# One more edge block of the next node tile merged into the node step, and the last exponential moved ahead of the norms

**Profile.** One profiled execution on the slowest core, in us unless ns is written; L12 is line 12 of the kernel. 1 busy time (PEld: TensorE's weight loads), 2 busy tenths in 40 slices (PEclk: granted clock), 3 DMA queues, 4 the chain that ended last, 5 costly groups with the idle time before them and its releaser, 6 DMA issues. The chain is left out here.

```text
span 3618.9 us, 81624 instructions
## 1 busy us (share of the span) xinstructions
PE 2809.4 (78%) x16239; PEld 2348.1 (65%) x16240; DVE 2476.4 (68%) x7565; ACT 1878.5 (52%) x5859; POOL 1980.3 (55%) x1965
## 2 busy tenths in 40 slices
PE   0577889999999999999999983766677777787850
PEld 0466777777777877878787772655555565566640
DVE  7466666666666666666666654777777777777766
ACT  2233444555555555555555542666666666666643
POOL 3677655444443433333333324777777777777752
PEclk9999999999999999999999995999999999989885
DMA  8999977766666655555555552333333333343433
GB/s 281 249 259 245 220 190 185 178 165 160 159 154 152 154 137 141 132 136 130 131 138 130 132 102 73 101 100 99 99 101 103 101 103 102 102 105 103 106 97 122
DMA packets 392307, 513.29 MB, mean 142 GB/s; under 512 B 141126, under 2 KB 207436, under 8 KB 392268
## 3 DMA queue, kind: packets, MB, share of 16 engines
q0 software_dynamic: 183168, 377.48, 41.6%
q1 hardware_dynamic: 177996, 106.55, 11.8%
q10 hardware_dynamic: 31104, 28.83, 2.6%
HBM read 478.59 MB, written 34.05 MB: 142 GB/s over the span
## 5 line engine op out<-in xcount | busy, mean ns | idle before, releaser
L706 POOL DMA_INDIRECT xg<-x_parts,idx x952 | 931.0, 978 | 1130.8 <-DMA idx<-in_srcT 885.7
L1414 POOL DMA_INDIRECT sums<-wh_table,gidx x960 | 984.2, 1025 | 306.2 <-issue 285.5
L1562 PE MATMUL ps_att<-sums,hits_r 128*128 128x260 f32 x1870 | 511.8, 407 | 0.0
L1456 ACT ACTIVATE sums<-sums 128x64 f32<-128x64 f32 x1880 | 487.9, 337 | 6.1
L1127 DVE SCALAR_TENSOR_TENSOR hid_low<-ps_hid,hid_high 128x512 fp32r<-128x512 f32 x461 | 316.3, 686 | 194.8 <-ACT hid_high L934 193.2
L934 ACT ACTIVATE hid_high<-ps_hid 128x512 fp32r<-128x512 f32 x461 | 273.0, 592 | 281.5 <-PE ps_hid L740 279.5
L738 PE MATMUL ps_hid<-ee_whl,ea_high 128*128 128x256 f32 x922 | 269.0, 313 | 145.1 <-DVE ea_low L1120 103.6
L1562 PEld LDWEIGHTS ps_att<-sums,hits_r 128*128 128x128 f32 x1870 | 353.1, 205 | 41.3
L754 PE MATMUL ps_sum<-xg,edge_hits 128*128 x920 | 285.8, 311 | 110.1 <-DVE edge_hits L1135 101.4
L800 PE MATMUL ps_w<-w_high,a_high 128*128 128x512 f32 x784 | 332.4, 424 | 1.3 <-DVE a_low L1175 0.8
L802 PE MATMUL ps_w<-w_high,a_low 128*128 128x512 f32 x784 | 310.1, 396 | 0.0
(11 more groups left out here) (222 smaller groups left out, 6671.8 us busy)
## 6 DMA issues: line engine op xcount, KB each, us to landing
ea<-in_eaT SPq DMA_DIRECT2D x476, 128.0 KB
sums<-wh_table,gidx POOLq DMA_INDIRECT x960
xg<-x_parts,idx POOLq DMA_INDIRECT x952, 3.5
arena<-in_x ACTq DMA_DIRECT2D x98, 128.0 KB, 2.1
wh_table<-arena ACTq DMA_DIRECT2D x49, 130.0 KB, 2.2
staged<-in_x SPq DMA_DIRECT2D x7, 896.0 KB, 11.2
x_parts<-x_high SPq DMA_DIRECT2D x7, 896.0 KB, 9.0
x_rows<-arena ACTq DMA_DIRECT2D x49, 128.0 KB, 3.4
```

What stands on the lines that cost most here:

```text
L706: g.indirect_dma_start(xg[:, BLOCK * u + k, :], None, e["x_parts"].bitcast(F32R), bass.IndirectOffsetOnAxis(ap=idx[u][:, k:k + 1], axis=0) ...
L1414: g.indirect_dma_start(rows_by_slot[:, GROUP * u + k, :], None, e["table"], bass.IndirectOffsetOnAxis(ap=idx[u][:, k:k + 1], axis=0)).then ...
L1456: ins = a.activation(row[:, 0:C], row[:, 0:C], ACT.Copy, scale=row[:, C:GROW])
L1562: mm = t.matmul(ps_sum[p % 2][:, :, :], hits[:, at, :], whg[:, at, :, :], start=(k == 0), stop=(k == GROUP - 1))
```

**Timings so far.**

| what | value |
|---|---|
| time, median of 3 (lowest to highest) | 3614.05 us (3613.07 to 3618.82) |
| the profiled execution, its span | 3621.26 us, 3618.9 us |
| TensorE (PE) busy | 2809.4 us, 78% |
| VectorE (DVE) busy | 2476.4 us, 68% |
| ScalarE (ACT) busy | 1878.5 us, 52% |
| GpSimd (POOL) busy | 1980.3 us, 55% |
| mean DMA rate | 142 GB/s |

**Task.**

```python
# layer 0: edge MLP, sum by destination, node MLP with norms
e = relu(ea @ ee_w1 + ee_b1) @ ee_w2 + ee_b2            # ea: 100000 x 64, plus self loops
agg = segment_sum(x[src] + e, dst)
h = (1 + eps) * x + agg
h = relu(ln(h @ w1 + b1)); h = relu(ln(h @ w2 + b2))    # width 1024
x = layernorm(x + relu(ln(x + h @ w3 + b3)))
# layer 1: graph attention, 4 heads of 64
Wh = x @ W.T
alpha = segment_softmax(leaky_relu(a_src.Wh[src] + a_dst.Wh[dst]), dst)
x = layernorm(x + elu(segment_sum(alpha * Wh[src], dst)))
# dst = int(6250 * uniform ** 2): the first node tiles have many edges, the last ones few
```

**Change tried.**

`AHEAD_BLOCKS` goes from 2 to 3. The third block's pairs go into the body, and the pairs that were there move: on TensorE between the two halves of the second layer's first output half, between its later pieces, and between the halves of the `w3` product; on ScalarE and VectorE to places that answer to these. The loop may now run once from block 3, and the plan's least number of blocks for a node tile becomes four. In `output_norm` VectorE no longer makes the negative part; ScalarE makes it as two steps (relu of the negated value, then the exponential of its negative), and does so for the next batch before it norms this one.

```diff
-AHEAD_BLOCKS = 2
+AHEAD_BLOCKS = 3
@@ Pairs.loop
-        return self.eng.Fori(AHEAD_BLOCKS, self.eng.snap(self.left, min_val=AHEAD_BLOCKS + 1, max_val=EDGE_TILES))
+        return self.eng.Fori(AHEAD_BLOCKS, self.eng.snap(self.left, min_val=AHEAD_BLOCKS, max_val=EDGE_TILES))
@@ edges_and_nodes, TensorE body
-                    for n in range(2):
-                        pe.wait_ge(a1_lo[n], t + 1)
-                        mm = exact_product(ps_w[0], a1_terms, w2_terms, half(0), range(KH // 2 * n, KH // 2 * (n + 1)), KH)
-                    mm.then_inc(a2_mm[0], 1)
+                    pe.wait_ge(a1_lo[0], t + 1)
+                    exact_product(ps_w[0], a1_terms, w2_terms, half(0), range(0, KH // 2), KH)
                 if follows(i):
                     pair(1)
+                if runs(i, 2):
+                    pe.wait_ge(a1_lo[1], i - 1)
+                    exact_product(ps_w[0], a1_terms, w2_terms, half(0), range(KH // 2, KH), KH).then_inc(a2_mm[0], 1)
+                if follows(i):
+                    pair(0)
...
-                    exact_product(ps_w[1], a1_terms, w2_terms, half(1), range(0, 3), KH)
+                    exact_product(ps_w[1], a1_terms, w2_terms, half(1), range(0, 4), KH)
...
                 if follows(i):
-                    pair(0)
+                    pair(1)
                 if runs(i, 2):
-                    exact_product(ps_w[1], a1_terms, w2_terms, half(1), range(3, 6), KH)
+                    exact_product(ps_w[1], a1_terms, w2_terms, half(1), range(4, 6), KH)
...
                     product(ps_x[:, 0:D + 2 * HEADS], x1T, e["gat_w"], range(KD), KD).then_inc(wh_mm, 1)
+                if follows(i):
+                    pair(0)
                 if runs(i, 2):
                     exact_product(ps_w[1], a1_terms, w2_terms, half(1), range(6, 8), KH).then_inc(a2_mm[1], 1)
-                if follows(i):
-                    pair(1)
                 if runs(i, 3):
...
-                    product(ps_x[:, 0:D], a2T, e["w3s"], range(KH), KH).then_inc(y_mm, 1)
+                    product(ps_x[:, 0:D], a2T, e["w3s"], range(0, KH // 2), KH)
+                if follows(i):
+                    pair(1)
+                if runs(i, 3):
+                    product(ps_x[:, 0:D], a2T, e["w3s"], range(KH // 2, KH), KH).then_inc(y_mm, 1)
@@ VectorE body
+                if follows(i):
+                    hid_rest(2)
+                    end_block()
+                    slot = begin_block(i + 1)
+                    low(2, slot)
                 if runs(i, 2):
                     leave(i - 2, not past(i, 2), 0, a2_mm, e["b2_all"], a2, a2_t, a2_out)
+                if follows(i):
+                    hid_rest(1)
+                    hit(1)
...
                 if follows(i):
+                    low(3, slot)
                     hid_rest(2)
                     end_block()
                     slot = begin_block(i + 1)
                     low(2, slot)
-                    hid_rest(1)
-                    hit(1)
-                    low(3, slot)
...
+                if follows(i):
+                    hid_rest(1)
+                    hit(1)
+                    low(3, slot)
                 if runs(i, 2):
                     leave(i - 2, not past(i, 2), 1, a2_mm, e["b2_all"], a2, a2_t, a2_out)
                 if follows(i):
@@ output_norm, ScalarE
+            def lowered(i):
+
+                act.wait_ge(low_set, i + 1)
+                nc.scalar.activation(low, high, ACT.Relu, scale=-1.0).then_inc(relu_set, 1)
+                act.wait_ge(relu_set, i + 1)
+                nc.scalar.activation(low, low, ACT.Exp, scale=-1.0).then_inc(exp_set, 1)
+
             def body(i, q, j):
-                act.wait_ge(low_set, i + 1)
-                nc.scalar.activation(low, low, ACT.Exp).then_inc(exp_set, 1)
+                if not isinstance(i, int) or i + 1 < BATCHES:
+                    lowered(i + 1)
                 act.wait_ge(res_set, i + 1)
@@ output_norm, VectorE
-                v.tensor_scalar(low, high, 0.0, None, ALU.min).then_inc(low_set, 1)
+                v.tensor_tensor(high.rearrange("p (h c) -> p h c", c=C), s[:, :, 0:C],
+                                den.rearrange("p (h c) -> p h c", c=1).to_broadcast([P, BATCH * HEADS, C]),
+                                ALU.mult).then_inc(low_set, 1)
```

More of the change, by code:

```diff
@@ L1027, in body @@
                     end_block()
+                    slot = begin_block()
+                    high(2, slot)
+                    relu(1)
                 if runs(i, 0):
@@ L1039, in body @@
                 if follows(i):
-                    slot = begin_block()
-                    high(2, slot)
+                    high(3, slot)
                 if runs(i, 4):
@@ L1055, in body @@
                 if follows(i):
-                    relu(1)
-                    high(3, slot)
+                    relu(2)
+                    end_block()
+                    slot = begin_block()
+                    high(2, slot)
                 if runs(i, 4):
@@ L1066, in body @@
                 if follows(i):
-                    relu(2)
-                    end_block()
+                    relu(1)
+                    high(3, slot)
                 if runs(i, 3):
@@ L1855, in output_norm @@
         stored = [sem("stored0"), sem("stored1")]
-        low_set, exp_set, var_set, res_set, normed, steps, pool_steps = [
-            sem(f"f_{n}") for n in "low exp var res normed steps pool_steps".split()]
+        low_set, relu_set, exp_set, var_set, res_set, normed, steps, pool_steps = [
+            sem(f"f_{n}") for n in "low relu exp var res normed steps pool_steps".split()]
         out, x1_dram = e["out"], e["x1_dram"]
@@ L1925, in body @@
                 ins.then_inc(normed, 1)
+            lowered(0)
             halves(act, body)
@@ L1937, in body @@
                 chain.step(v.reciprocal(den, den))
-                chain.step(v.tensor_tensor(high.rearrange("p (h c) -> p h c", c=C), s[:, :, 0:C],
-                                           den.rearrange("p (h c) -> p h c", c=1).to_broadcast(
-                                               [P, BATCH * HEADS, C]), ALU.mult))
-                v.tensor_scalar(low, high, 0.0, None, ALU.min).then_inc(low_set, 1)
+                if not isinstance(i, int) or i > 0:
+                    dve.wait_ge(exp_set, i)
+                v.tensor_tensor(high.rearrange("p (h c) -> p h c", c=C), s[:, :, 0:C],
+                                den.rearrange("p (h c) -> p h c", c=1).to_broadcast([P, BATCH * HEADS, C]),
+                                ALU.mult).then_inc(low_set, 1)
+                dve.wait_ge(low_set, i + 1)
                 dve.wait_ge(x1_in[q], (j + 1) * 16)
```

**Outcome.** Change in run time: +10.1%.

| | before | after |
|---|---|---|
| time, median | 3613.56 us | 3976.3 us (3965.04 to 3980.08) |
| ratio, 95% interval | | 1.1006 (1.0975 to 1.1036) |
| profiled execution, its span | 3621.26 us, 3618.9 us | 3980.08 us, 3978.2 us |
| mean granted clock of TensorE | 0.947 | 0.897 |
| TensorE busy | 2809.4 us | 3046.1 us |

The kernel is 10% slower, by 363 us; the forecast was 60 us. The last row says where: the stage of edges and node steps ends 382.9 us later. All that follows, attention and `output_norm`, is 24 us shorter in these two records.

A forecast was written before the change was run, and what follows sets the result against it. TensorE was taken to bound the stage of edges and node steps. Padding 68, late-tile order +12, early tiles near 0 and output_norm -12 gave +68, less a few us for overlap: about 3674 us, 8 times in 10 between 3640 and 3700.

The forecast's parts named there:

- The padding: Late node tiles: least number of blocks becomes four, adding some 24 padding blocks of 24 matmuls, 2.8 us each, together 68 us.
- The second wait: Loop's first one-hot: pair(1) behind half of w3 slides hid_rest(2) by 1.6 us; net 0.5 us a late tile, 12 us.
- The 8 us that the forecast took off its sum: Whole sum: less a few us because late waits overlap, giving about 3674 us.
- The first wait: Second merged block in the body: no wait named there; a block is priced as its 24 matmuls, 2.8 us.
- The clock: Stage of edges and node steps: TensorE busy 93.6 of 100 us at 1700, at full clock; no clock term summed.
- The early tiles: Early node tiles: one loop block less, worth about 0.7 us, cancels the order's cost; near 0.
- The end: output_norm: VectorE loses its 1.1 us minimum, the norm and next load come later; 1.5 us a batch, 12 us off.
- The other side: Merged pairs remove nearly all TensorE idle, 2.1 us per tile; with 20 us from output_norm, 3600 us; faster 0.06.
- the waits for h_low and for the scaled rows vanish: TensorE in node tiles: these waits, about 0.9 us a tile, should vanish since more product stands before them.

**Why the prediction was wrong.**

The measured time is 3976.3 us where 3674 us were forecast, with 3640 to 3700 as the range. That the kernel gets slower was right, and the size was missed by a factor of six.

**The main cause** is two waits of TensorE in each node tile, 2.8 and 2.5 us long, for a one-hot matrix from VectorE, together with the half clock that comes with them. With only the orders that make them wait put right, and all blocks and the rest of the change kept, the kernel took 3638.2 us instead of 3976.3: 338 of the 363 us.

**The padding: right.** The forecast was 24 more blocks at 2.8 us, 68 us. The products into `ps_hid` went from 922 to 1018, four to a block, which is 24 blocks, and in the kernel without the long waits the last 24 node tiles took 67.6 us more than before. The same padding in the old order, where it all falls into the loop, cost 97 us in the whole kernel and 92.1 in these tiles.

**The second wait: the mechanism right, its price not.** It was said that the last pair behind half of the w3 product would delay VectorE's hidden rows by 1.6 us, and so the loop's one-hot, for which TensorE waited 0.8 us. In the trace it waits 2.5 us. But only the 1.6 us were counted, nothing for the clock; they were netted against waits that vanish, to 0.5 us a tile, and that for the 24 late tiles alone. With this one part of the change made alone, and no block added, the kernel took 3715.9 us against 3609.4: 106 us, or 2.2 us for each of 48 tiles. The 8 us that the forecast took off its sum, since late waits overlap, had no row behind them; here two waits in one tile cost 54 us more together than apart.

**The first wait: not seen at all.** This is the step that failed most. The new block in the body was priced as its 24 matmuls, 2.8 us, with operands ready in time. TensorE now asks for that block's one-hot 3.6 us after VectorE has begun the statistics of a1 (the first layer's result), where it asked after 7.5 us before, while VectorE's and ScalarE's orders still have the statistics and the norm of a1 in front of it: two statistics of 0.64 us, the factors, ScalarE's norm of 1.24 us, hidden rows of 0.57 and 0.69 us, and only then the one-hot, some 6 us in all. TensorE waits 2.8 us. The forecast followed such a chain for the loop's first block and did not follow it for the second merged block. With ScalarE and VectorE reordered there and nothing else, the kernel took 3742.4 us: 234 us back.

**The clock: not in the sum.** The forecast noted the full clock of the late stage and took it for given. In the trace after, TensorE is idle from 2005.0 us, the granted clock goes from 1.00 to 0.50 (2.4 to 1.2 GHz) in that wait, and is back only at about 2013.6. Behind the second wait it is at 0.50 again, from 2030.7 to 2034.1. From 1500 to 2000 us every tile shows both, 6.8 and 3.4 us, 10.2 of the 44.4 us that a tile takes. What this costs is seen where the work is the same: for its 16815 matmuls TensorE is busy 3046.1 us in the kernel after and 2874.3 us in the kernel without the long waits. These 172 us are half of the 346 us between the two records, and the other half is idle time. The direct test: with the first wait filled by 1152 needless matmuls (136 us of them in all) the kernel took 3843.2 us, 133 us less than with the wait empty. The Trainium skill describes such a pattern, in "TensorE: Matmul & The Clock Gate", section "HAM oscillation — how this bites in real kernels": a wait in each turn of a loop lowers the clock each time, and the extra time is half of the time spent throttled. The trace of the kernel after agrees with the first, here with waits on another engine instead of a DMA: the clock falls at all 22 long waits that were read. Where only the loop's wait was left, it fell at 8 of 12. For the second, about 9 of the 10.2 us fall on matmuls, whose half is 4.6 us a tile; measured are 4.1, as follows.

**A late node tile as a sum.** Before 33.6 us, after 44.4 (distance of the closing products), 10.8 more. From 1500 to 2000 us TensorE is busy 31.5 us a tile before and 38.4 after, 6.9 more: 2.8 for the block, and 4.1 for the half clock. Its waits go from 31.8 us in 14.9 tiles to 67.2 in 11.3, 2.1 to 6.0 us a tile, 3.8 more (the terms are rounded).

**The early tiles: wrong, both ways.** Near 0 was forecast. In the kernel without the long waits the first 25 node tiles close 32.0 us earlier, where 0.7 us a tile was put down for one loop block less; that this block alone is worth 1.3 is not shown, as other waits moved with it. In the kernel after they close at 1413.1 instead of 1284.1 us, 129 us later, as they have the two waits too.

**The end: right in kind.** 12 us were forecast off `output_norm`. From VectorE's first step there to the end of the span it took 97.2 us after and 106.5 before: 9.3 us less. As said, the norm comes later and with it the next load, which now stands in the chain that ended last. From that chain, after (start, us, what):

```profile
3903.75 7.10 DMA sums<-x_rows
3910.97 2.04 DVE sums L1980
...
3928.38 7.68 DMA sums<-x_rows
```

Two batches in 24.6 us, 12.3 each, against 13.0 before.

**The other side.** The case for a faster kernel was that merged pairs would remove nearly all idle time. Even with both long waits out, TensorE waits 1.3 us in each tile for h_low, the low part of the first layer's input, and the kernel stays at 1.0078 (1.0062 to 1.0095) of the time before. So the forecast that the waits for h_low and for the scaled rows vanish came true in the kernel after by luck in its first half: that kernel shows no wait for h_low because TensorE is late already. With the long waits out the one for h_low is longer than the 0.5 us of before; only the one for the scaled rows stays away.

**What to carry to other kernels.**

When work is moved into a busy engine's order, follow what it needs through the in-order queues of every engine that feeds it, at each place where it is put; the place that was not checked cost 234 us here. When the busy engine is TensorE at full clock, price a new wait of the length met here (2.5 us and more) at that length and at the half clock that may follow. Moving the feeders of the pair ahead of the statistics and the norm recovered those 234 of the 363 us. A padding block that fits between products costs its matmuls (2.8 us), and one in a loop with waits costs a third more (3.8 us).

**What the runs showed that was not expected.**

- Waits of the same length differ in what they do to the clock. In the kernel after, all 22 long waits from 1500 to 2000 us lowered it, those of 2.5 us too. Where the loop's wait stood alone in a tile it lowered the clock, mostly for 3.4 us, in 8 of 14 tiles (the w3 product split in the kernel before), in 8 of 12 (the first wait removed) and in 6 of 12 (the first wait filled). In the last of these one wait of 2.73 us left the clock at 1.00, and another of 2.73 us was followed by 6.8 us at half. What decides it was not tried.
- The two waits of a tile cost more together than apart: taking out the second saves 158 us while the first stands and 104 us once it is gone. The clock goes with it: the second wait adds 5.1 us a tile at half clock while the first stands (10.2 against 5.1), and 2.3 us when it does not (2.3 against 0). The 2.8 us between cost at most half, 1.4 us a tile or 67 us in 48 tiles, an estimate from these traces, which is enough for the 54.
- More matmuls made the kernel faster: 1152 that compute nothing new, for 133 us less.
- Beside the 9.3 us of `output_norm`, the part behind the last node tile's edges is another 14 us shorter in the record after. Fewer idle gathers trail the stage (18 instructions against 5 on GpSimd in the 106 us from 2094 before and the 103 us from 2477 after). But 8.5 of the 14 us lie behind attention's first gather (1285.2 us before and 1276.7 after, up to `output_norm`), so the idle gathers can hardly be all of it; the cause was not tried.
